# Two-layer decoder on one core: an expert stage divided over two rounds, with every engine's order of work laid out anew

**Profiler page.** How to read it: one execution, slowest core, us unless ns; L and a number is a source line. 1 busy time by engine, 2 the same in 40 slices (tenths; PEclk the granted TensorE clock), 3 DMA queues, 4 the chain that set the end, 5 groups by cost and what they waited for, 6 DMA issues and landing times.

```text
span 1157.5 us, 29112 instructions
## 1 busy us (share of the span) xinstructions
PE 861.2 (74%) x12409; PEld 703.1 (61%) x12409; DVE 672.0 (58%) x1899; ACT 480.9 (42%) x1249; POOL 378.1 (33%) x469
## 2 busy tenths in 40 slices
PE   5888888888737554588446877778788877888885
PEld 4666666666514433366335766677677776777775
DVE  3676777777446778011144675666666655656543
ACT  1434434344332213233123654554556545545653
POOL 2444445354203237100033343333333432332320
PEclk9999999999758866699856899999999989989988
DMA  9900000000020012311420000000000000000000
GB/s 283 318 3 3 2 3 2 2 2 2 1 91 1 1 22 89 96 35 35 82 65 6 7 8 10 5 8 9 7 9 8 9 8 4 9 7 4 5 4 6
DMA packets 35539, 36.62 MB, mean 32 GB/s; under 512 B 3807, under 2 KB 28068, under 8 KB 35282
## 3 DMA queue, kind: packets, MB, share of 16 engines
q1 hardware_dynamic: 31480, 30.17, 9.2%
q0 software_dynamic: 2048, 2.78, 1.5%
q10 hardware_dynamic: 1882, 1.81, 0.5%
HBM read 27.72 MB, written 8.45 MB: 31 GB/s over the span
## 4 chain that ended last, share of the span: by engine, by line
PE 43%; DVE 19%; ACT 14%; issue 10%; POOL 10%; DMA 2%; SPq 1%; ACTq 1%; POOLq 0%; DVEq 0%
PE bank L1618 4%; PE bank L1596 4%; PE bank L1400 4%; ACT L762 3%; PE bank L658 3%; PE bank L651 3%; PE bank L1628 3%; PE bank L1603 3%; POOL x_slots L998 2%; PE bank L1408 2%; PE bank L1646 2%; POOL weights L1545 2%; POOL weights L1531 2%; PE bank L1638 2%; DVE chain L851 2%
## 5 line engine op out<-in xcount | busy, mean ns | idle before, releaser
L521 POOL TENSOR_TENSOR weights<-weights,table 128x1 f32<-128x1 f32 x96 | 53.5, 562 | 266.5 <-DVE weights L516 266.5
L1851 DVE RECIPROCAL weights<-bank 128x64 f32<-128x64 f32 x64 | 31.0, 526 | 106.0 <-PE bank L1618 106.0
L1769 ACT ACTIVATE work<-bank,vec 128x128 f32<-128x128 f32 x256 | 74.2, 393 | 28.1 <-PE bank L1628 27.2
L625 PE MATMUL bank<-work,early 128*128 128x128 f32 x512 | 70.5, 290 | 13.5 <-ACT work L779 8.5
L625 PEld LDWEIGHTS bank<-work,early 128*128 128x128 f32 x512 | 63.0, 198 | 20.1 <-DVE work L852 7.6
L1646 PE MATMUL bank<-early,small 128*128 128x128 f32 x512 | 74.0, 292 | 1.3 <-issue 1.3
L1628 PE MATMUL bank<-weights,early 128*128 128x128 f32 x512 | 72.2, 287 | 0.0
L1513 POOL DMA_INDIRECT weights<-y_slots,idx x32 | 33.1, 1036 | 109.3 <-DMA y_slots<-early 101.8
L1646 PEld LDWEIGHTS bank<-early,small 128*128 128x128 f32 x512 | 66.9, 204 | 3.0 <-issue 1.7
L1628 PEld LDWEIGHTS bank<-weights,early 128*128 128x128 f32 x512 | 65.6, 201 | 2.0 <-issue 0.2
L762 ACT ACT_TABLE_LOAD x50 | 64.2, 1283 | 0.9
(11 more groups left out here) (321 smaller groups left out, 2350.7 us busy)
## 6 DMA issues: line engine op xcount, KB each, us to landing
early<-in_itok_BxS SPq DMA_DIRECT2D x20, 256.0 KB, 5.9
weights<-in_L_ffn_ew SPq DMA_DIRECT2D x2, 2048.0 KB, 16.5
x_slots<-r_all SPq DMA_DIRECT2D x1, 2560.0 KB, 11.2
y_slots<-early SPq DMA_DIRECT2D x16, 128.0 KB, 1.8
sw<-in_L_ffn_sw SPq DMA_DIRECT2D x4, 256.0 KB, 4.4
early<-in_sel SPq DMA_DIRECT2D x1, 1024.0 KB, 8.8
out<-x_all SPq DMA_DIRECT2D x16, 64.0 KB, 1.6
early<-in_x SPq DMA_DIRECT2D x1, 896.0 KB, 9.4
```

The lines of the kernel that those rows point to most:

```text
L521: pool.tensor_tensor(b.rstd, b.ve, k.minus_half, ALU.pow).then_inc(rstd_ready, 1)
L625: mm = pe.matmul(bank[:, c * P:(c + 1) * P], head_halves(k, base, c, half), b.xT, start=True, stop=True)
L1769: ins = act.activation(x.hid[:, (4 * q + m) * P:(4 * q + m + 1) * P], bank[:, m * P:(m + 1) * P], ACT.Silu, bias=vec(k, "L1_ffn_b1", 4 * q ...
```

**Starting point.**

| of the kernel before | value |
|---|---|
| median of three runs | 1167.14 us |
| profiled execution: time / span | 1159.32 / 1157.5 us |
| busy over the span: TensorE, VectorE, ScalarE, GpSimd | 861.2, 672.0, 480.9, 378.1 us |
| one round of layer 0 (one `L851` to the next round's: 242.83, 261.19 us) | 18.36 us |
| one round of layer 1 (tile 0's first N transpose `L1665` at 606.0, tile 15's at 1104.6 us) | 33.24 us in the mean |
| from that last one to the end of the span | 52.9 us |
| 900 to 932 us, about one round of layer 1: TensorE, VectorE, ScalarE, GpSimd busy | 25.60, 19.43, 17.96, 12.11 us |
| granted TensorE clock there, and from 675 to 868 us | 0.94, 0.98 of full |
| TensorE idle in such a round, over 0.3 us each: for x5's norm, GELU, the rotary sums on GpSimd, the exponentials, "issue" | 1.61, 1.25, 0.89, 0.41, 1.75 us |

**Computes.**

```python
x = _layernorm(x + L0_attn(x))       # 16 heads of 64, rotary, causal; relu(out @ W_o1) @ W_o2, then a norm with gamma
x = _layernorm(x + L0_xattn(x, ctx)) # one head of 128, each sequence against its own context
x = _layernorm(x + L0_ffn(x))        # 16 gated experts with capacity, 2 per token, plus 2 shared
x = _layernorm(x + L1_attn(x))       # norm, 16 heads of 8, causal, projection; norm, GELU MLP of 512
x = _layernorm(x + L1_xattn(x, ctx)) # 16 heads of 8 with a bias matrix from token ids
x = _layernorm(x + L1_ffn(x))        # below

probs = softmax(xf @ router_w + router_b)          # 64 experts
tw, ti = top_k(probs, 8); tw = tw / sum(tw)
routed = sum over e of cw[e] * (silu(xf @ W1[e] + B1[e]) @ W2[e] + B2[e])   # hidden 32 each, 2048 together
shared = sum over 2 of silu(xf @ W1 + B1) @ W2 + B2                         # hidden 256 each
return routed + shared
```

**Change tried.** Layer 1's stage E is cut in two. E now does the router, the hidden layers of the routed and shared experts and the top-8 weights of tile t-3; a new stage F, one round later (tile t-4), spreads the weights over the hidden units (`unit_weights`, `weighted`), multiplies by the second matrices (`routed_output`), and does the last norm and the store. So there are 20 rounds and five tiles in flight; `shid` and `x5b` have two buffers each. On TensorE the 16 `routed_output` products are spread over the second half of the round in pieces of six, two, four, two and two, three of them between the small matmuls of D's attention outputs; `unit_weights` stands at the start of the round, its second half behind `weighted` of the first. The transposes of N and E come after D's projections. On ScalarE the copy of `v` comes ahead of GELU, and the router's exponentials move behind the last SiLU and the load of the Exp table. On VectorE `weighted` comes ahead of and behind the rotary products, and the router's first part after them. On GpSimd the rotary sums come ahead of `own_heads`.

In layer 0 the gamma scaling, the residual sum and the statistics of the first norm (`b.y`) move from the start of the next round's VectorE work, between the two `shift_half`, to the end of the round, and the cross attention's row maximum moves in between the rotary products of q.

```diff
@@ -245,7 +245,7 @@
     B = second_buffers(k)
-    second = [[Turn(t - lag) if 0 <= t - lag < TILES else None for lag in range(4)] for t in range(TILES + 3)]
+    second = [[Turn(t - lag) if 0 <= t - lag < TILES else None for lag in range(5)] for t in range(TILES + 4)]
@@ -598,7 +598,6 @@
     if C:
-        rstd(pool, k, b, s.var_ab, 2 * C.u + 2, s.rstd_ab)
@@ -612,6 +611,7 @@
         rstd(pool, k, b, s.var_ab, 2 * B.u + 1, s.rstd_ab)
+        rstd(pool, k, b, s.var_ab, 2 * B.u + 2, s.rstd_ab)
@@ -854,11 +856,6 @@
         shift_half(0)
-    if C:
-        link(dve.scalar_tensor_tensor(b.y, b.o[:, 0:P], b.mv[:, 0:1], k.gamma[:, :], ALU.subtract, ALU.mult))
-        dve.wait_ge(s.rstd_ab, 2 * C.u + 1)
-        link(dve.scalar_tensor_tensor(b.y, b.y, b.rstd, C.tile(k.x_all), ALU.mult, ALU.add))
-        ln_stats(dve, link, b, b.y, s.var_ab)
@@ -879,12 +876,15 @@
         rotate(b.k, (b.a[3], b.a[2]), s.k_ps, s.k_parts)
-    if C:
+    def cross_max():
...
         dve.tensor_scalar(x.nmx, x.mx, -float(D) ** -0.5, None, ALU.mult).then_inc(s.nmax_done, 1)
+
     if A:
-        rotate(b.q, (b.a[0], b.a[1]), s.q_ps, s.q_parts)
+        rotate(b.q, (b.a[0], b.a[1]), s.q_ps, s.q_parts, cross_max if C else None)
+    elif C:
+        cross_max()
@@ -896,6 +896,10 @@
         ln_stats(dve, link, b, b.o[:, 0:P], s.var_ab)
+        link(dve.scalar_tensor_tensor(b.y, b.o[:, 0:P], b.mv[:, 0:1], k.gamma[:, :], ALU.subtract, ALU.mult))
+        dve.wait_ge(s.rstd_ab, 2 * B.u + 1)
+        link(dve.scalar_tensor_tensor(b.y, b.y, b.rstd, B.tile(k.x_all), ALU.mult, ALU.add))
+        ln_stats(dve, link, b, b.y, s.var_ab)
@@ -1532,17 +1537,17 @@
         pool.wait_ge(s.x5_done, E.n)
-        if E.u:
-            pool.wait_ge(s.out_done, E.u)
-        pool.tensor_tensor(x.x5b, n.x5[E.u % 2], k.sb2_a, ALU.add).then_inc(s.x5b_done, 1)
+        if E.u > 1:
+            pool.wait_ge(s.out_done, E.u - 1)
+        pool.tensor_tensor(x.x5b[E.u % 2], n.x5[E.u % 2], k.sb2_a, ALU.add).then_inc(s.x5b_done, 1)
     if D_:
+        for at, t in enumerate((d.q, d.k)):
+            pool.wait_ge(s.qk_parts, 2 * D_.u + at + 1)
+            pool.tensor_tensor(t[0], t[0], t[1], ALU.add).then_inc(s.roped, 1)
...
         own_heads(d, d.v, s.ownD)
-        for at, t in enumerate((d.q, d.k)):
-            pool.wait_ge(s.qk_parts, 2 * D_.u + at + 1)
-            pool.tensor_tensor(t[0], t[0], t[1], ALU.add).then_inc(s.roped, 1)
@@ -1570,13 +1575,13 @@
         pool.tensor_tensor(xa, xa, z.x3b, ALU.add).then_inc(s.xa_done, 1)
-    if E:
-        rstd(pool, k, x, s.varE, E.n, s.rstdE)
-
-
-def second_tensor(pe, k, s, B, Z, D_, N, E):
+    if F:
+        rstd(pool, k, x, s.varE, F.n, s.rstdE)
+
+
+def second_tensor(pe, k, s, B, Z, D_, N, E, F):
     z, d, n, x = B
-    y = x.bank[3][:, 0:P]
+    y = x.bank[0][:, 0:P]
@@ -1639,12 +1646,9 @@
-    def routed_outputs(q):
-        pe.wait_ge(s.g_done, 4 * E.u + q + 1)
-        for m in range(4 * q, 4 * q + 4):
-            w = slice(m * P, (m + 1) * P)
-            mm = pe.matmul(y, x.g[:, w], k.w2_exp1[:, w], start=False, stop=(m == M1 - 1))
-        return mm
+    def routed_output(m):
+        w = slice(m * P, (m + 1) * P)
+        return pe.matmul(y, x.g[:, w], k.w2_exp1[:, w], start=False, stop=(m == M1 - 1))
@@ -1653,29 +1657,27 @@
         pe.transpose(d.bank[0][:, 0:P], z.h, k.ident).then_inc(s.hT_ps, 1)
-    if E:
-        pe.wait_ge(s.x5_done, E.n)
-        if E.u:
-            pe.wait_ge(s.hid_done, 4 * E.u)
-        pe.transpose(x.bank[0][:, 0:P], n.x5[E.u % 2], k.ident).then_inc(s.x5T_ps, 1)
-    if N:
-        pe.wait_ge(s.h2_done, N.n)
-        if N.u:
-            pe.wait_ge(s.varN, 2 * N.u)
-        pe.transpose(n.bank[0][:, 0:P], d.h2[N.u % 2], k.ident).then_inc(s.h2T_ps, 1)
+    if F:
+        pe.wait_ge(s.cwT_done, F.n)
+        pe.wait_ge(s.hid_done, 4 * F.n)
+        unit_weights(0)
...
         pe.matmul(d.bank[0][:, P:2 * P], d.hT, k.w_qkv1[:, 2 * P:], start=True, stop=True).then_inc(s.qk_ps, 1)
+    if N:
+        pe.wait_ge(s.h2_done, N.n)
+        if N.u:
+            pe.wait_ge(s.varN, 2 * N.u)
+        pe.transpose(n.bank[0][:, 0:P], d.h2[N.u % 2], k.ident).then_inc(s.h2T_ps, 1)
     if E:
-        pe.wait_ge(s.x5T_done, E.n)
-        if not E.u:
-            pe.wait_ge(k.late_loaded, 16 * 3)
-        else:
-            pe.wait_ge(s.g_done, 4 * E.u)
-        pe.matmul(x.bank[1][:, 0:E1], x.x5T, k.w_router[:, :], start=True, stop=True).then_inc(s.rt_ps, 1)
+        pe.wait_ge(s.x5_done, E.n)
+        pe.transpose(x.bank[3][:, 0:P], n.x5[E.u % 2], k.ident).then_inc(s.x5T_ps, 1)
+    if F:
+        pe.wait_ge(s.g_done, 4 * F.u + 2)
+        unit_weights(2)
@@ -1683,12 +1685,18 @@
     if E:
+        pe.wait_ge(s.x5T_done, E.n)
+        if not E.u:
+            pe.wait_ge(k.late_loaded, 16 * 3)
+        if F and F.u:
+            pe.wait_ge(s.varE, F.u)
+        pe.matmul(x.bank[0][:, P:P + E1], x.x5T, k.w_router[:, :], start=True, stop=True).then_inc(s.rt_ps, 1)
...
             w = slice(m * P, (m + 1) * P)
-            mm = pe.matmul(x.bank[2][:, w], k.sw1_1[:, w], x.x5T, start=True, stop=True)
+            mm = pe.matmul(x.bank[3][:, w], k.sw1_1[:, w], x.x5T, start=True, stop=True)
         mm.then_inc(s.shid_ps, 1)
-        if E.u:
-            pe.wait_ge(s.varE, E.u)
+        if F:
+            pe.wait_ge(s.g_done, 4 * F.u + 3)
@@ -1696,21 +1704,27 @@
         mm.then_inc(s.f2_ps, 1)
-    if E:
-        pe.wait_ge(s.routed, 2 * E.n)
-        pe.transpose(x.bank[1][:, P:2 * P], x.cw2, k.ident).then_inc(s.cwT_ps, 1)
-        routed_hidden(1)
...
         scores(d.bank, d.q[0], d.k[0], s.scoredD, D_, True)
+    if E:
+        if F:
+            pe.wait_ge(s.g_done, 4 * F.n)
+        routed_hidden(1)
...
         pe.transpose(n.bank[0][:, 2 * P:3 * P], n.x4, k.ident).then_inc(s.x4T_ps, 1)
-    if E:
-        pe.wait_ge(s.cwT_done, E.n)
-        pe.wait_ge(s.shid_done, E.n)
-        unit_weights(0)
+    if F:
+        pe.wait_ge(s.shid_done, F.n)
+        if E:
+            pe.wait_ge(s.routed, 2 * E.u + 1)
+        elif F.u:
+            pe.wait_ge(s.varE, F.u)
+        pe.matmul(y, x.cwT[0:E1, :], k.b2_exp1[:, :], start=True, stop=False)
+        for m in range(4):
+            w = slice(m * P, (m + 1) * P)
+            pe.matmul(y, x.shid[F.u % 2][:, w], k.sw2_1[:, w], start=False, stop=False)
@@ -1723,47 +1737,54 @@
         routed_hidden(3)
-        pe.wait_ge(s.g_done, 4 * E.u + 2)
-        unit_weights(2)
-        pe.wait_ge(s.hid_done, 4 * E.u + 3)
-        pe.matmul(y, x.cwT[0:E1, :], k.b2_exp1[:, :], start=True, stop=False)
-        for m in range(4):
-            w = slice(m * P, (m + 1) * P)
-            pe.matmul(y, x.shid[:, w], k.sw2_1[:, w], start=False, stop=False)
-        routed_outputs(0)
+    if F:
+        pe.wait_ge(s.g_done, 4 * F.n)
+        for m in range(6):
+            routed_output(m)
...
         turn_probabilities(d, s.expD, s.pTD_ps)
-    if E:
-        routed_outputs(1)
+    if F:
+        for m in range(6, 8):
+            routed_output(m)
...
         pe.wait_ge(s.pTD_done, 2 * D_.n)
-        outputs(d).then_inc(s.oD_ps, 1)
+        outputs(d, (8, 9, 10)).then_inc(s.oD_ps, 1)
+    if F:
+        for m in range(8 if not D_ else 11, 12):
+            routed_output(m)
...
         pe.wait_ge(s.pTN_done, 2 * N.n)
-        outputs(n).then_inc(s.oN_ps, 1)
-    if E:
-        routed_outputs(2)
+        outputs(n, None).then_inc(s.oN_ps, 1)
+    if F:
+        for m in range(12, 14):
+            routed_output(m)
...
         pe.matmul(d.bank[0][:, 2 * P:3 * P], d.oT, k.w_o[:, :], start=True, stop=True).then_inc(s.aoD_ps, 1)
+    if F:
+        for m in range(14, M1):
+            mm = routed_output(m)
+        mm.then_inc(k.y_ps, 1)
+    if E:
+        pe.wait_ge(s.shid_done, E.n)
+        pe.wait_ge(s.routed, 2 * E.n)
+        pe.transpose(x.bank[3][:, 0:P], x.cw2, k.ident).then_inc(s.cwT_ps, 1)
...
         pe.matmul(n.bank[0][:, 2 * P:3 * P], n.oT, k.wo1x, start=True, stop=True).then_inc(s.aoN_ps, 1)
-    if E:
-        routed_outputs(3).then_inc(k.y_ps, 1)
-
-
-def second_scalar(act, k, s, B, Z, D_, N, E):
+
+
+def second_scalar(act, k, s, B, Z, D_, N, E, F):
...
     def routed_hidden(q):
-        bank = x.bank[0 if q % 2 else 3]
+        bank = x.bank[1 + q % 2]
@@ -1797,21 +1819,14 @@
         ins.then_inc(s.gelu_done, 1)
-    if D_:
-        if D_.u:
-            act.wait_ge(s.ownD, D_.u)
-        act.wait_ge(s.qk_ps, 2 * D_.n)
-        act.activation(d.v, d.bank[0][:, P:2 * P], ACT.Copy).then_inc(s.v_done, 1)
...
             w = slice(m * P, (m + 1) * P)
-            ins = act.activation(x.shid[:, w], x.bank[2][:, w], ACT.Silu, bias=vec(k, "L1_ffn_sb1", m))
+            ins = act.activation(x.shid[E.u % 2][:, w], x.bank[3][:, w], ACT.Silu, bias=vec(k, "L1_ffn_sb1", m))
...
         routed_hidden(0)
-        act.wait_ge(s.cwT_ps, E.n)
-        act.activation(x.cwT, x.bank[1][:, P:2 * P], ACT.Copy).then_inc(s.cwT_done, 1)
@@ -1823,6 +1838,10 @@
```

(117 more changed lines are left out.)

**Estimate beforehand.** TensorE was taken to bound layer 1's rounds, busy 25.60 of 32 us. With layer 1 near zero, 1167 - 12 for layer 0 + 5 for fill and drain gave 1160 us, 8 in 10 between 1132 and 1182 us.

**After the run.** The edit cost 1.5% of the run time.

The changed kernel takes 1184.06 us (four runs, 1179.27 to 1185.64) against 1166.78 us: 1.0153 of the time before, 95% interval 1.0106 to 1.0199. Measured again beside the later runs it took 1180.55 us against 1160.81 us, 1.0151 (1.0083 to 1.0220). It is slower by 1.5%. The profiled execution took 1185.64 us, its span is 1183.8 us.

What follows compares the result with a forecast made beforehand.

Steps and rivals of the forecast that it cites:

- Layer 0 wins 12 us: Layer 0: the norm's work moves into VectorE's idle time at the round's end, winning about 0.75 us a round over 16 rounds.
- Three waits vanish: Layer 1, TensorE: waits for x5's norm, GELU and the rotary sums, 1.61, 1.25 and 0.89 us, should nearly vanish.
- "issue" loses half a microsecond: Layer 1, TensorE: 1.75 us of issue time may lose half a microsecond, as larger products stand among the small ones.
- Two new waits of 2.9 us for the weighting and 1.5 to 2.5 us more for the exponentials: Layer 1, TensorE: 2.9 us before the second `unit_weights`; 1.5 to 2.5 us more before D's exponentials, behind the router's.
- the sum in layer 1 is near zero: Layer 1: shorter old waits against new ones, from -1 to +1 us a round over 16 rounds.
- the change moves work about but removes none, so only those waits can shrink: Layer 1: TensorE is busy 25.60 of 32 us; only its short waits on other engines can shrink, about 4.2 us won.
- Fill and drain cost 5 us: Whole kernel: filling and draining the pipeline adds 5 us to the total.
- the twentieth round is paid for by a shorter nineteenth: Layer 1, pipeline end: the extra round's time is offset by a shorter round before it; no separate size given.
- The strongest way to slower: Layer 1: both new waits in full, issue time still 1.75 us: +1.8 us a round, +29 us, giving 1184 us with layer 0.

Runs made afterwards that it cites:

- one wait filled: The changed kernel with the second `unit_weights` moved behind the shared experts' hidden layer on TensorE: 1168.12 us against 1159.72 us for the kernel before, 1.0074.

**Why the prediction was wrong.**

The prediction was 1160 us (no change); the change made the kernel 1.5% slower, 1184.06 us. Layer 0's part won 16 us, and two costs in layer 1 outweigh it. The main cause is the new order of TensorE's work there: with it a round is 34.12 and 33.71 us in the mean, in two profiled executions, instead of 32.58. With two pieces of that order moved (the second `unit_weights` behind the shared experts' hidden layer; six products of the second expert matrices ahead of the turn of D's probabilities, none among the small ones) the same divided kernel took 1144.31 us, 0.9856 of the time before, with rounds of 31.59 us. Dividing the stage has a second cost of about the same size, a longer end of the pipeline, which those two moves leave nearly as it is: 101.8 and 104.5 us behind the last tile's projection instead of 83.4, and 100.7 us with them.

- *Layer 0 wins 12 us.* Right in mechanism, a little small. By itself this part took the kernel to 0.9861 of its time, 16 us; a round went from 18.36 to 17.23 us, 1.13 us and not 0.75.
- *Three waits vanish and "issue" loses half a microsecond.* They did (1.61, 1.25 and 0.89 us in one round; none of the three is left), and "issue" lost more, from 2.2 to 0.7 us a round.
- *Two new waits of 2.9 us for the weighting and 1.5 to 2.5 us more for the exponentials.* They came: up to 2.60 us for the weighting, 2.15 us a round in the mean, and for the exponentials 2.88 instead of 0.41 us. The Trainium skill says in "PSUM — Partial Sum Buffer", section "Engine vs sequencer instructions", that matmuls start and complete in program order; the trace agrees, as the GELU layer's first product, whose input was ready, stood behind the waiting `unit_weights` until 907.81 us.
- *So the sum in layer 1 is near zero.* The terms as forecast, 4.25 us won and 4.4 to 5.4 us lost, give 0.15 to 1.15 us more a round, up to 18 us in 16 rounds, and not -1 to +1 us; the total took them as nothing. For the idle time nothing is what came: TensorE idled for 75.8 us in 12 rounds before the change and for 75.8 and 74.4 us after it, in two executions. The step that failed is "the change moves work about but removes none, so only those waits can shrink": it took TensorE's busy time as fixed. The same instructions were busy for 348.28 and 341.91 us in 12 rounds instead of 324.54. One part is shown: large products set among small ones cost more than by themselves. At full clock a round is busy for 26.42 instead of 25.62 us, 9.6 us in 12 rounds, and with only those products put behind the small ones TensorE was busy for 333.93 us. In the second execution the granted clock was 0.95 of full, as before the change, so there the clock explains little of the 17.4 us more. In the first it was 0.93, which by an estimate is 2 x 0.07 x 424 = 59 us at the lower level (1.2 of 2.4 GHz) against 2 x 0.05 x 416 = 42 us, or 8 to 9 us more of busy time; the two differ by 6.4 us. Of the 17.4 us some 8 us stay without an account, and as the granted clock has two digits, up to 4 us of them may still be clock.
- *The clock, which the forecast left out.* In one round it was low from the end of a wait of 2.60 us, and the next pieces took 2.08 and 2.07 us instead of 1.16. The two moves won 3.0% together where they won 0.8% and 0.9% alone, and with both the granted clock over 12 rounds was 0.97. But it does not follow the idle time: it was 0.95 with 75.8 us idle before the change, 0.97 with 76.5 us when only layer 0 was changed, 0.93 with 75.8 and 0.95 with 74.4 us in the changed kernel's two executions, 0.95 with one wait filled (63.7 us) and 0.97 with both moves (61.4 us). So why it was low in the one execution stays open, and the gain that the two moves have only together is not shown to be the clock's. The Trainium skill describes for another kernel, in "TensorE: Matmul & The Clock Gate", section "A second HAM failure mode: psum-queue depth-cycling" (HAM is the clock gate), how TensorE "micro-idles between MM groups frequently enough that HAM oscillates" between the two levels; this trace shows both levels within the rounds, and no run here shows that shorter idle times are the cause.
- *Fill and drain cost 5 us, the twentieth round is paid for by a shorter nineteenth.* Mis-sized: they cost 18.4 and 21.1 us in the two executions. The nineteenth round is shorter, but does not pay. From the last tile's transpose in E to the last round's `unit_weights` it was 18.3 us where the undivided kernel took 24.8 us to its end, and the twentieth adds 16.1 us: 34.4 us. The nineteenth holds the whole of F for the tile before, which in the undivided kernel had been done a round earlier: behind that transpose TensorE was busy for 21.92 us instead of 14.43. Of the 18.4 us the other 8.8 lie in the rounds before it; they were not tried apart. Behind the last tile's projection as a whole TensorE was busy for 10.6 us more and idle for 7.8 us more.
- *The strongest way to slower, 1184 us, by both waits in full and "issue" unchanged.* The time was met by luck, not the way: "issue" fell, the idle time stayed equal, and the longer busy time and the drain took its place. Nor do its terms give it: 5.4 - 3.75 = 1.65 us a round, not 1.8, and it leaves out the 5 us of fill and drain.

**What to carry to other kernels.**

Give each wait on an in-order engine work to stand ahead of it, and follow that work when it is moved: two pieces in other places were worth 36 us of 1181 here. Then look at the idle time as a whole, as it can come back elsewhere: with the six products ahead of the turn alone it stayed at 75.0 us in 12 rounds, and what was won was busy time. Don't take an engine's busy time as fixed under a new order; compare it, for the same instruction count, beside the idle time. Another stage in a software pipeline is paid at the end, by the whole work of that stage for the tile before the last; compare the time behind the last tile's entry, not only the round. Here dividing the stage did not pay even in the better order: it took 0.9856 of the time before, and layer 0's part without it 0.9861, as 15 rounds shorter by 1.0 us stand against an end longer by 17.3 us. Compare medians before traces, too: the two first profiled executions differed by 26.3 us where the medians differed by 17.3.

**What the runs showed of the hardware.**

- 32 small matmuls followed by one large product (two instructions) took 0.81 us (926.74 to 927.55 us, in the changed kernel); 128 small ones in a row took 1.49 us (929.95 to 931.44 us), so 32 of them 0.37 us, and two instructions of the large kind 0.22 us by themselves: 0.2 us is lost at each such change, and four of these groups stand in a round, which makes the 0.8 us.
- Where a round's 256 small matmuls (64 by 32, 64 columns) stand in a row, TensorE stops after 114 to 250 of them, waiting for nothing that the profile shows: 22.2 to 24.5 us over 12 rounds in 13 or 14 times (kernel before, six products ahead of the turn, both moves). With four large products between the two halves it was 7.6 us in 12 times.
- The granted clock differs between executions of one kernel. Over the span it was 0.881 to 0.895 in the changed kernel's eight executions and 0.891 to 0.904 in those of the kernel before that ran beside the others; with the six products ahead of the turn alone it was lower still, 0.879 to 0.889, though that kernel was 1% faster than the changed one.
